# A Fourier mixer on eight cores: GpSimd's work reordered at the image boundary, sums of magnitudes in two parts

**Profiler page.** The page is one execution under the profiler, slowest core; times in us unless marked ns, Lnnn a source line. Parts: engine busy times, 40 slices in busy tenths (PEclk is TensorE's granted clock), DMA queues, the critical chain, the costliest instruction groups (busy, mean ns, idle before and its releaser), DMA issues.

```text
span 602.2 us, 16194 instructions; the slowest of 8 cores (594.5 to 602.2 us)
## 1 busy us (share of the span) xinstructions
PE 567.0 (94%) x6306; PEld 488.2 (81%) x6306; DVE 511.3 (85%) x1008; ACT 442.8 (74%) x832; POOL 377.7 (63%) x488
## 2 busy tenths in 40 slices
PE   5978999999998999999999799999999989999795
PEld 5966888879997777779999588777999768887794
DVE  1765898899998599999999579999999869998797
ACT  3854888887776498897778378888777657777684
POOL 4018777714569777750557967772356987884297
PEclk9989999999999799999999899999999989999799
DMA  8855344203773444530776445442377411110055
GB/s 234 254 143 125 110 134 139 68 8 96 224 243 140 137 139 139 157 113 8 223 233 225 143 113 145 137 139 63 120 231 240 149 39 35 34 34 23 36 193 193
DMA packets 50024, 80.71 MB, mean 134 GB/s; under 512 B 8886, under 2 KB 22172, under 8 KB 49948
## 3 DMA queue, kind: packets, MB, share of 16 engines
q1 hardware_dynamic: 49792, 79.61, 43.4%
q10 hardware_dynamic: 156, 0.07, 0.0%
HBM read 45.08 MB, written 25.17 MB: 117 GB/s over the span
## 4 chain that ended last, share of the span: by engine, by line
PE 67%; DVE 13%; ACT 8%; POOL 5%; issue 3%; DMA 3%; SPq 0%; POOLq 0%; ACTq 0%
PE banks L545 13%; PE banks L652 13%; PE banks L615 9%; PE banks L608 5%; PE banks L573 5%; PE banks L669 3%; DVE banks L1073 3%; PE banks L671 3%; PE banks L670 3%; PE banks L683 2%; PE banks L684 2%; PE banks L685 2%; ACT above L819 2%; PE banks L579 2%; PE banks L577 2%
## 5 line engine op out<-in xcount | busy, mean ns | idle before, releaser
L499 POOL TENSOR_TENSOR ring<-ring,above 128x252 f32<-128x252 f32 x72 | 48.5, 674 | 102.4 <-DVE ring L1113 102.2
L490 POOL TENSOR_TENSOR imag_rest<-xs,inputs 96x512 f16<-96x512 f32 (+2 forms) x68 | 75.7, 1113 | 41.0 <-ACT inputs L794 32.8
L483 POOL CAST inputs<-xs 96x1024 f16<-96x1024 f32 x60 | 62.0, 1033 | 56.5 <-DVE xs L1049 56.5
L1073 DVE SCALAR_TENSOR_TENSOR banks<-banks,scaled,above 128x768 f32<-128x768 f32 (+1 forms) x60 | 60.7, 1011 | 27.3 <-ACT above L819 23.4
L669 PE MATMUL banks<-gh_high,zt 128*128 128x128 f16 x384 | 70.8, 222 | 6.2 <-DVE zt L1096 6.2
L493 POOL TENSOR_TENSOR inputs<-xs,inputs 96x512 f16<-96x512 f32 (+2 forms) x68 | 75.7, 1113 | 0.0
L545 PE MATMUL banks<-fx_scaled,xt 128*128 128x128 f32 x576 | 75.0, 276 | 0.0
L819 ACT ACTIVATE above<-banks,scaled 128x768 f32<-128x768 f32 (+1 forms) x60 | 53.1, 886 | 24.4 <-PE banks L652 23.9
L670 PE MATMUL banks<-gh_rest,zt 128*128 128x128 f16 x384 | 70.8, 222 | 0.0
L671 PE MATMUL banks<-gh_low,zt 128*128 128x128 f16 x384 | 70.8, 222 | 0.0
L545 PEld LDWEIGHTS banks<-fx_scaled,xt 128*128 128x128 f32 x576 | 69.3, 192 | 0.6
(11 more groups left out here) (186 smaller groups left out, 2001.0 us busy)
## 6 DMA issues: line engine op xcount, KB each, us to landing
xt<-x SPq DMA_DIRECT2D x47, 512.0 KB, 4.7
ring<-x SPq DMA_DIRECT2D x72, 256.0 KB, 3.7
out<-ring SPq DMA_DIRECT2D x72, 256.0 KB, 2.7
out<-xt SPq DMA_DIRECT2D x24, 256.0 KB, 2.1
inputs<-imag_rest SPq DMA_DIRECT2D x56, 96.0 KB, 2.3
t_high<-t_high SPq DMA_DIRECT2D x116, 32.0 KB, 2.1
xt<-x SPq DMA_DIRECT2D x2, 256.0 KB, 3.7
zt<-w SPq DMA_DIRECT2D x1, 192.0 KB
```

The source lines that it names most:

```text
L483: nc.gpsimd.tensor_copy(high[k % 2][0:C, :, 0:m * P], xs[k % 2][:, :, 0:m, :].rearrange("c r k m -> c r (k m)")).then_inc(x_high, 1)
L490: nc.gpsimd.tensor_tensor(imag_rest[k % 2][:, 0:m * P], imag, high[k % 2][0:C, 1, 0:m * P], ALU.subtract).then_inc(imag_ready, 1)
L1073: nc.vector.scalar_tensor_tensor(d, d, lam[n % 2], above[:, 0:m, :], ALU.add, ALU.min).then_inc(z_ready, 1)
```

**Old kernel.**

| What | Value |
|---|---|
| time, median of 3 runs | 605.35 us (604.32 to 608.79) |
| the profiled execution | 604.02 us, span 602.2 us on the slowest core |
| busy share of the span | PE 94%, DVE 85%, ACT 74%, POOL 63% |
| one sum of magnitudes (128x1024, from SBUF) | 1,050 ns, and 193 ns to read the accumulator, x48 |
| one ReLU of D's output starts after the other (L819), image 0 / images 1 and 2 / image 3 | every 5.26 us / 5.02 us / 4.85 us |
| TensorE's steps 2 to 13 in image 1 (205.55 to 260.07) | 54.5 us |
| TensorE waits for GpSimd's inputs (L608 <- L493) | 5.5 us in 3 times, 1.8 us at most |
| TensorE waits for the last rests of z (L669 <- L1096) | 6.2 us in 4 times, 4.1 us in the last image |
| granted clock, 336 to 340 us, 342 to 346 us | 1.00, 0.50 |

**Computes.**

```python
xs = jnp.fft.rfft2(xf32, axes=(1, 2))               # x: (4, 128, 128, 768)
xs = xs.reshape(B, H, Wm, NUM_HEADS, BLOCK)         # 8 heads of 96 channels, Wm = 65
o1r = relu(xr @ w1[0] - xi @ w1[1] + b1[0])
o1i = relu(xi @ w1[0] + xr @ w1[1] + b1[1])
o2r = o1r @ w2[0] - o1i @ w2[1] + b2[0]
o2i = o1i @ w2[0] + o1r @ w2[1] + b2[1]
out_c = softshrink(o2r, LAMBDA) + 1j * softshrink(o2i, LAMBDA)
out = jnp.fft.irfft2(out_c, s=(H, W), axes=(1, 2)) + x
```

**Change tried.** GpSimd takes `split_x` of step 2 of the next image ahead of the odd adds of groups 22 and 23 instead of behind them, and SyncE its `pack` ahead of the stores of those groups. Every sum of magnitudes is done in two parts, of 3 and of 5 channels; in the middle part the first stands ahead of `split_z` and `relu`, the second where the whole one stood. In the last image VectorE's `rest_z` of step 14 is issued one step earlier, ahead of the shrink of step 15.

```diff
+    SUM_SPLIT = 3
...
-        sums = sb("sums", [P, LOADS])
+        sums = sb("sums", [P, 2 * LOADS])
...
             for n in range(IMAGES):
                 for k in range(NCH):
                     repeat_t2(n, k)
-                    if is_packed(k + 2):
+                    if is_packed(k + 2) and (n == 0 or k > 0):
                         pack(n, k + 2)
...
                     i = n * GROUPS + g
+                    if g == GROUPS - 2:
+                        pack(n + 1, 2)
                     store_ring(i)
...
-                for k in range(-1 if n == 0 else 0, NCH):
+                for k in range(-1 if n == 0 else 1, NCH):
                     if k + 2 < NCH:
                         split_x(n, k + 2)
                 for g in range(GROUPS):
-                    if GROUPS - 3 <= g < GROUPS - 1 and n + 1 < IMAGES:
-                        split_x(n + 1, g - GROUPS + 3)
+                    if g == GROUPS - 3 and n + 1 < IMAGES:
+                        split_x(n + 1, 0)
+                    if g == GROUPS - 2 and n + 1 < IMAGES:
+
+                        split_x(n + 1, 1)
+                        split_x(n + 1, 2)
                     if n + 1 < IMAGES or g + 1 < GROUPS:
                         add_odd(n, g)
...
-            def sum_x(n, q):
+            def sum_x(n, q, part):
                 act.wait_ge(x_loaded[q], 16 * (n + 1))
...
-                if n or q:
-                    act.wait_ge(summed, n * LOADS + q)
+                if n or q or part:
+                    act.wait_ge(summed, 2 * (n * LOADS + q) + part)
                 if n:
                     act.wait_ge(l1_ready, n)
-                nc.scalar.activation(magnitude[:], xt[:, q * CL:(q + 1) * CL, :].rearrange("p c h -> p (c h)"),
-                                     ACT.Abs, accum_out=sums[:, q:q + 1]).then_inc(summed, 1)
+                first, end = q * CL + (SUM_SPLIT if part else 0), q * CL + (CL if part else SUM_SPLIT)
+                nc.scalar.activation(magnitude[:, 0:(end - first) * H], xt[:, first:end, :].rearrange("p c h -> p (c h)"),
+                                     ACT.Abs, accum_out=sums[:, 2 * q + part:2 * q + part + 1]).then_inc(summed, 1)
...
-                sum_x(0, q)
+                sum_x(0, q, 0)
+                sum_x(0, q, 1)
...
                     if k == -1 and n == 0:
                         split_x(n, 1)
+
+                    for q in sums_at(k):
+                        if n + 1 < IMAGES:
+                            sum_x(n + 1, q, 0)
                     if MERGED <= k - 1 and k + 3 < NCH:
                         split_z(n, k - 1)
...
                     for q in sums_at(k):
                         if n + 1 < IMAGES:
-                            sum_x(n + 1, q)
+                            sum_x(n + 1, q, 1)
...
                     if k == NCH - 3:
                         rest_z(n, k - 1)
-                    if k == LAST:
+                    if k == (LAST if more else LAST - 1):
                         rest_z(n, LAST - 2)
```

More of the change, by code:

```diff
@@ L260, in l1_sums @@
         def l1_sums(n):
-            return d_slots(SUMMED if n else 0)[:, 0, 2 * C:2 * C + LOADS]
+            return d_slots(SUMMED if n else 0)[:, 0, 2 * C:2 * C + 2 * LOADS]
         def e_bank(g):
@@ L549, in channel_sums @@
             def channel_sums(n):
-                pe.wait_ge(summed, (n + 1) * LOADS)
+                pe.wait_ge(summed, 2 * (n + 1) * LOADS)
                 nc.tensor.matmul(l1_sums(n), ones[:], sums[:], start=True, stop=True).then_inc(l1_ready, 1)
```

**Outcome.** The kernel now needs 0.8% more time.

The changed kernel took 612.15 us (median of 10 runs, 608.91 to 627.81) against 605.85 us before (median of 10, on the same chips); the ratio is 1.008, with a 95% interval of 1.0058 to 1.0102. It is slower by 0.8%, or 4.9 us. One of the ten runs of the changed kernel (627.81 us) was disturbed, and the ratio leaves it out.

The account below looks back on a forecast made before the run. The prediction took TensorE, 94% busy, to bound most of the kernel. Its terms, +0.6 - 2.4 + 2.6 + 2.5 - 0.9, came to about +2 us, hence 607 us, range 601 to 610.

Parts of the forecast that it names:

- the main mechanism: Image boundary: stage D of step 1 waits for copies of t2 issued behind late stores, 1.3 us later at two boundaries.
- The removed wait: Image boundary: the third step's inputs start 2.5 us earlier, and TensorE's wait of 1.8 us for them goes.
- How late stage D starts: Boundary, step 1: stage D starts near 344.7 instead of 343.44, 1.3 us later at two boundaries, even at the third.
- The clock and the middle part after the wait: After the idle time before stage D: granted clock of 0.50 lasts longer, 0.5 us more at two boundaries, 1.5 at the third.
- The sums of magnitudes in two parts: Middle stage: ScalarE's step falls below TensorE's 4.85 us, 1.2 us less in images 1 and 2; image 0 costs 0.6 us.
- The rest of z in the last image: Last image: a rest of z (1.01 us) moves into an idle 0.97 us, 0.9 us less.
- the likeliest case: Whole kernel: time within 1% of the kernel before, chance 0.80.
- the range: Whole kernel: 601 to 610 us, around a forecast of 607 us.
- the forecast 2.4 us: Whole kernel: sum of the terms +0.6 - 2.4 + 2.6 + 2.5 - 0.9, which the prediction gave as about +2 us.

**Why the forecast had the main mechanism right and the loss too small.**

The main cause of the measured 0.8% is the order of SyncE's transfers at the image boundary. The stores of the last two groups wait for adds that GpSimd now does later, and the copies of t2 that stage D of the next image's step 1 needs stand behind those stores. With only the order at the boundary changed, the kernel was 0.98% slower (610.97 us). With the whole change, but those copies issued ahead of the stores, it was 0.99% faster than before (599.16 us). The load of the next x, which stands between the stores and the copies, is half of the wait: with it put behind the copies, TensorE waited 2.8 instead of 5.5 us, and the time was level with before (605.45 us).

- **The removed wait.** The forecast said that TensorE's 1.8 us wait for GpSimd's inputs would go, and that nothing would come of it because stage D would wait for the copies of t2. Both held. The wait for the inputs is gone from the list, and waits of 5.5, 5.5 and 2.7 us for the copies stand in it. The Trainium skill says, on its page "DMA: Bandwidth & Descriptors", section "Anatomy of one DMA — SWDGE (gpsimd) path", that a DMA's wait on a semaphore happens on the issuing sequencer before dispatch. The trace agrees for SyncE: the copies went out at 344.75, behind stores that waited until 342.64, which is 63.1 us after the start of stage E; put ahead of the stores they went out after 58.7 us, so they had long been ready.
- **How late stage D starts.** The forecast put it 1.3 us later at two boundaries and even at the third. It was 1.9 and 1.8 us later, and 0.0 us. The copies went out 63.06 us after the start of stage E, close to the forecast (63.3). The term was too small because they landed in 4.1 and 4.2 us on the slowest core (3.4 to 4.8 us over all eight) instead of the 3.7 us at most that was taken from before. They ran beside two fresh stores and a load; with the load put behind them they landed in 1.8 us. The idle time ahead of stage D, forecast at 3 to 5 us, was 5.0 to 6.2 us at two boundaries and 2.7 us at the third.
- **The clock and the middle part after the wait.** The forecast gave 0.5 us to a longer stretch at half clock, at each of two boundaries. This is the step that failed most. With the order alone changed, the middle parts of images 1 and 2 grew by 1.9 and 2.3 us. Over the 10 us behind the start of stage D the granted clock, a mean over eight cores, was 0.92 and 0.97 before and 0.75 and 0.73 with that order: about 1.7 and 2.5 us of full-clock time lost. Stage D's first pair of products takes 0.43 us at full clock and 0.71 us at half. Before the change it took 0.71 us on four of eight cores at the first boundary and on one at the second; in the changed kernel on all eight at the first, and on seven at the second, with 0.68 us on the eighth. The forecast had read the low clock from the slowest core, where it was there already at both, and so counted only how much longer it would last. On many cores it was new. At the third boundary 1.5 us were forecast and 1.1 us came (the same mean clock fell from 0.96 to 0.86). The Trainium skill's page "TensorE: Matmul & The Clock Gate", section "HAM oscillation — how this bites in real kernels", tells of the same pattern: the array waits for a DMA and starts the next block throttled. The trace agrees, with a granted clock of 0.50 over the 2 us in which stage D started after its 5.5 us wait.
- **The sums of magnitudes in two parts.** The forecast was 1.2 us less in each of two images, since ScalarE's step would fall from 5.02 us to TensorE's 4.85 us, and 0.6 us more at the start. The step did fall to 4.85 us. The split cost 0.18 us per sum (0.50 and 0.72 us from start to next start, against 1.04 us for the whole one) and not 0.35. With the sums alone changed, the kernel took 602.24 us, 3.3 us less than before (interval 1.8 to 4.9), where the forecast's terms give 1.8 us less. The middle parts of images 1 and 2 became only 0.2 and 1.0 us shorter in its profiled execution; the granted clock behind the start of stage D was also lower there (0.86 and 0.92, against 0.92 and 0.97 before), which costs about 0.5 us in each. In the changed kernel this gain hides a part of the loss: the middle parts of images 1 and 2 are 1.4 and 1.8 us shorter than with the order alone.
- **The rest of z in the last image.** The forecast took 0.9 us off for an instruction that moves into idle time. It brought nothing: 5.97 us from ScalarE's instruction to stage E before and after, and TensorE's wait is 4.13 and 4.14 us. Its old place was itself filling a wait. VectorE's next shrink needs ScalarE's output, which needs VectorE's shrink before it, and the rest had stood in just that gap. VectorE now idles 0.71 us there. The step missed because it counted VectorE's busy time as its chain; ScalarE's order set the time.

The time stayed within 1%, as the likeliest case had it, but above the range. The sum, from the profiles: 1.1 us too little for the later stage D, about 2.5 us for the middle parts behind it, 0.9 us for the rest of z, and 0.6 us too much elsewhere. Together these turn the forecast 2.4 us into the 6.3 us that the profiles show up to the last stage E. The timed ratio is a little less, 4.9 us.

**What to carry to other kernels.**

When an engine's order is changed so that one wait goes, follow what the deferred work releases. Here two stores waited for it, and a queue issued in a fixed order made everything behind them late, also copies that had long been ready. Put the transfer that the bottleneck needs next ahead of the ones that only save results. Before taking time off for an instruction moved into a gap, look at whether its old place was a gap too.

**What the runs showed of the hardware.**

The same 32 KB copies, issued the same way, landed in 1.8 to 2.1 us (eight cores, two boundaries) with two 256 KB stores ahead of them, and in 3.4 to 4.8 us when a 512 KB load stood between the stores and the copies. With that load ahead but the stores already some 3 us old, as in the kernel before, it was 3.0 to 4.0 us.

Before the change TensorE sat idle for 1.8 us, resumed 3.2 to 4.2 us ahead of stage D of step 1, and then idled up to 1.5 us right ahead of it (first two boundaries). Its clock at the start of that stage then differed from core to core: stage D's first pair of products took 0.71 us on four cores and 0.43 to 0.65 us on the others at the first boundary, and 0.43 us on six cores, 0.60 on one and 0.71 on one at the second. Behind 5.0 to 6.2 us of idle time the pair took 0.68 to 0.71 us on all eight. With the copies ahead of the stores it took 0.43 us on all eight cores at all three boundaries. So one core's trace does not tell what such a wait costs the others.
